# First layer of a four-layer kernel: group norm's inverse root as one power on GpSimd, mixing products in two banks, the first key part later

## The diff under test

The mixing product goes to two banks: the 128 outputs of the first four mixes are computed first (`maa`); the 32 outputs of the fifth (`maab`) are split, one contraction block ahead of the `mix` products and one between the second and third of them. The fifth `mix` product moves behind `dec2`. Of the key part K0, the first half moves from ahead of the `mix` products to behind `dec1`, and the second half from among them to behind the fourth spread product; K1 runs whole after the fifth spread. In y1 the bonus product comes first and the reads last. The group norm's inverse root was ScalarE's Sqrt, a VectorE reciprocal and one Newton step; it becomes one `pow` on GpSimd. GpSimd takes over the two first `low_part` operations and a seventh read from VectorE; VectorE takes one of the three additions of `mix` from GpSimd. ScalarE issues the two loads of `w0` before it waits for `cols`, and no longer touches Sqrt's table. Bank pins follow.

```diff
--- before.py
+++ after.py
@@ -152,10 +152,11 @@
     def pinned(owner, **at):
         return [(name, owner, pin) for name, pin in at.items()]
 
-    p = norm("a", (4, 5)) + pinned("s", maa=0) + [(f"mix{f}", "v", n + 1) for n, f in enumerate(MIX_ORDER[:4])]
-    p += pinned("s", K0=5) + [(f"mix{MIX_ORDER[4]}", "v", 0)] + pinned("s", dec1=1, k=2) + pinned("w", dec2=6) + pinned("s", v=3) + pinned("r", r=7)
-    p += pinned("v", vb0=4, vb1=5, vb2=0, vb3=1, vb4=2) + pinned("s", K1=3) + pinned("v", vb5=4)
-    p += pinned("s", g=5) + pinned("v", bonus=0, vb6=1, vb7=2) + pinned("s", K2=3, V0=4) + pinned("v", y0=5, y1=0, var=6)
+    p = norm("a", (4, 5)) + pinned("s", maa=0) + [(f"mix{f}", "v", n + 1) for n, f in enumerate(MIX_ORDER[:2])]
+    p += pinned("s", maab=6) + [(f"mix{f}", "v", n + 3) for n, f in enumerate(MIX_ORDER[2:4])] + pinned("s", dec1=1, k=2)
+    p += pinned("w", dec2=6) + [(f"mix{MIX_ORDER[4]}", "v", 0)] + pinned("s", v=3) + pinned("r", r=7)
+    p += pinned("v", vb0=4, vb1=1, vb2=0, vb3=2) + pinned("s", K0=5) + pinned("v", vb4=4) + pinned("s", K1=3) + pinned("v", vb5=1)
+    p += pinned("s", g=5) + pinned("v", bonus=0, vb6=2, vb7=4) + pinned("s", K2=3, V0=1) + pinned("v", y0=5, y1=0, var=6)
     p += pinned("s", V1=7, K3=0) + pinned("v", rs=1) + pinned("s", K4=2) + tokens("wo", (3, 4)) + pinned("s", V2=5, K5=6)
     p += norm("f", (7, 0)) + pinned("s", V3=1) + pinned("v", kk=2) + pinned("s", rr=3) + tokens("fv", (4, 5)) + pinned("s", K6=6, V4=7, K7=0)
     p += norm("b", (6, 2)) + fill('b', 3) + tokens("ao", (4, 5), "s") + norm("c", (6, 2)) + tokens("co", (4, 5), "s") + norm("d", (6, 1))
@@ -335,7 +336,7 @@
         def wide(ap, n, shape):
             return ap.unsqueeze(n).broadcast_to(shape)
 
-        POOL_READS = 6
+        POOL_READS = 7
         turns = BankTurns(bank_plan(), ps, S("bank_full"), {"v": S("bank_free_v"), "s": S("bank_free_s"), "w": S("scan"), "r": S("read_v")},
                           {"dec2": EC * S0, "r": EC * S0 // 2 - POOL_READS})
         LN = {n: k for k, n in enumerate("afbcdghi")}
@@ -739,22 +740,30 @@
                 pe.matmul(ps[:, NB - 1, 0:T], ident[:, :], still[:, :], start=True, stop=True)
 
             pe.wait_ge(S("maa_in"), 48)
-            bank = turns.open(pe, "maa")
-            for k in range(EC):
-                pe.wait_ge(S("t1"), k + 1)
-                pe.matmul(bank[:, 0:T], maa_w1[:, k, 0:P], t1[:, k, :], start=(k == 0), stop=(k == EC - 1), skip_group_check=True)
-                m = pe.matmul(bank[0:RANK, T:2 * T], maa_w1[:, k, P:MIX * RANK], t1[:, k, :], start=False, stop=(k == EC - 1),
-                              skip_group_check=True)
-            turns.close(m)
-            pe_part(pe, "K0", (0,))
-            pe.wait_ge(*turns.emptied("maa"))
-            for n, f in enumerate(MIX_ORDER):
-                if n == 4:
-                    pe_part(pe, "K0", (1,))
+            bank, bank_b = turns.open(pe, "maa"), turns.open(pe, "maab")
+
+            def mixing_b(k):
+                m = pe.matmul(bank_b[0:RANK, 0:T], maa_w1[:, k, P:MIX * RANK], t1[:, k, :], start=(k == 0), stop=(k == EC - 1))
+                if k == EC - 1:
+                    turns.close(m)
+
+            def mix(f):
                 w, r = (maa_w2a, RANK * f) if f < 4 else (maa_w2b, 0)
                 src = xx1a if f < 4 else xx1b
                 pe_channels(pe, turns.open(pe, f"mix{f}"), lambda k, e: w[r:r + RANK, e * P:(e + 1) * P],
                             lambda k: src[r:r + RANK, :], kc=1)
+
+            for k in range(EC):
+                pe.wait_ge(S("t1"), k + 1)
+                m = pe.matmul(bank[:, 0:T], maa_w1[:, k, 0:P], t1[:, k, :], start=(k == 0), stop=(k == EC - 1))
+            turns.close(m)
+            mixing_b(0)
+            pe.wait_ge(*turns.emptied("maa"))
+            mix(MIX_ORDER[0])
+            mix(MIX_ORDER[1])
+            mixing_b(1)
+            mix(MIX_ORDER[2])
+            mix(MIX_ORDER[3])
 
             def mix_ready(f):
                 pe.wait_ge(S("x5"), MIX_ORDER.index(f) + 1)
@@ -771,6 +780,7 @@
             for k in range(EC):
                 m = pe.matmul(bank[0:DEC, 0:T], dec_w1[:, k, :], mixed(1)[:, k, :], start=(k == 0), stop=(k == EC - 1))
             turns.close(m)
+            pe_part(pe, "K0", (0,))
             pe.wait_ge(S("w0_in"), 16)
             project("k", 0, W0.index('Wk'))
 
@@ -793,7 +803,8 @@
                     else:
                         pe.wait_ge(S("read_v"), n - POOL_READS + 1)
                     for j in range(2 * i, 2 * i + 2):
-                        pe.matmul(bank[:, 0:T], centre[:, j, :], st[:, e, j, 0:T], start=(j == 0), stop=False)
+                        m = pe.matmul(bank[:, 0:T], centre[:, j, :], st[:, e, j, 0:T], start=(e == 0 and j == 0), stop=(e == 1 and j == S0 - 1))
+                return m
 
             def read_end(e, bank):
                 pe.wait_ge(*turns.emptied("bonus"))
@@ -801,15 +812,17 @@
 
             pe.wait_ge(*turns.emptied("dec1"))
             pe_channels(pe, turns.open(pe, "dec2"), lambda k, e: dec_w2[:, e * P:(e + 1) * P], lambda k: d1[:, :], kc=1)
+            pe.wait_ge(*turns.emptied("maab"))
+            mix(MIX_ORDER[4])
             project("v", 2, W0.index('Wv'))
             pe.wait_ge(S("w0r_in"), 16)
             project("r", 3, W0.index('Wr'))
             pe.wait_ge(S("spread_set"), 1)
             for n in range(4):
                 spread(n)
-            pe_part(pe, "K1", (0,))
+            pe_part(pe, "K0", (1,))
             spread(4)
-            pe_part(pe, "K1", (1,))
+            pe_part(pe, "K1")
             spread(5)
             project("g", 4, W0.index('Wg'))
             pe.wait_ge(S("centre_in"), 16)
@@ -831,8 +844,9 @@
             pe_part(pe, "V0", (1,))
             read_end(0, bank_y0)
             bank = turns.open(pe, "y1")
-            read_pairs(1, bank, range(4))
-            read_end(1, bank)
+            pe.wait_ge(*turns.emptied("bonus"))
+            pe.matmul(bank[:, 0:T], centre[:, S0, :], bv[:, 1, :], start=True, stop=False)
+            turns.close(read_pairs(1, bank, range(4)))
             pe_part(pe, "V1", (0,))
             pe.wait_ge(S("consts_in"), 16)
             bank = turns.open(pe, "var")
@@ -880,10 +894,11 @@
             pe_part(pe, "K7")
 
         def act_layer0(s):
+            s.wait_ge(S("x_in"), 16)
+            s.dma_start(z_a[:, 0:2 * EC * E], d['w0'][:, 0:2 * EC * E]).then_inc(S("w0_in"), 16)
+            s.dma_start(z_a[:, 2 * EC * E:4 * EC * E], d['w0'][:, 2 * EC * E:4 * EC * E]).then_inc(S("w0r_in"), 16)
             s.wait_ge(S("cols_in"), 16)
             s.activation(warm[:, :], cols[:, 0:1], ACT.Tanh)
-            s.dma_start(z_a[:, 0:2 * EC * E], d['w0'][:, 0:2 * EC * E]).then_inc(S("w0_in"), 16)
-            s.dma_start(z_a[:, 2 * EC * E:4 * EC * E], d['w0'][:, 2 * EC * E:4 * EC * E]).then_inc(S("w0r_in"), 16)
             act_norm(s, "a", 'a_ln1_w', 'a_ln1_b')
             s.wait_ge(S("ident_in"), 16)
             s.activation(spread_v.rearrange("p d (h j) -> p d h j", j=S0),
@@ -892,9 +907,9 @@
             s.wait_ge(S("ctx_in"), 16)
             s.activation(ctx_hi[:, :, :], ctxT[:, :, :], ACT.Copy).then_inc(S("ctx_hi"), 1)
             bank = turns.wait_full(s, "maa")
-            s.activation(xx1a, bank[:, 0:T], ACT.Tanh)
-            turns.done(s.activation(xx1b, bank[0:RANK, T:2 * T], ACT.Tanh), "maa")
-            act_part(s, "K0")
+            turns.done(s.activation(xx1a, bank[:, 0:T], ACT.Tanh), "maa")
+            bank = turns.wait_full(s, "maab")
+            turns.done(s.activation(xx1b, bank[0:RANK, 0:T], ACT.Tanh), "maab")
             bank = turns.wait_full(s, "dec1")
             turns.done(s.activation(d1, bank[0:DEC, 0:T], ACT.Tanh), "dec1")
             act_rows(s)
@@ -906,14 +921,15 @@
                  .then_inc(S("w_exp"), 1)
             s.wait_ge(S("w_exp"), EC)
             s.activation(two(decay), rkvw["w"], ACT.Exp, scale=-1.0).then_inc(S("w_done"), 1)
-            act_split(s, 0)
             bank = turns.wait_full(s, "v")
             s.activation(v_hi[:, :, :], two(bank), ACT.Copy).then_inc(S("v_hi"), 1)
-            act_split(s, 1)
+            act_split(s, 0)
             s.wait_ge(S("v_lo"), EC)
             turns.done(s.activation(rkvw["v"], two(bank), ACT.Copy), "v")
             turns.wait_full(s, "r")
             s.activation(rkvw["r"], two(received), ACT.Copy).then_inc(S("r_out"), 1)
+            act_split(s, 1)
+            act_part(s, "K0")
             act_part(s, "K1")
             bank = turns.wait_full(s, "g")
             turns.done(s.activation(gate, two(bank), ACT.Silu), "g")
@@ -930,14 +946,11 @@
 
             gate_scaled(0)
             gate_scaled(1)
-            s.activation(warm[:, :], ident[:, 0:1], ACT.Sqrt)
             act_part(s, "K2")
             act_split(s, 2)
             act_part(s, "V0")
             squared(0)
             squared(1)
-            s.wait_ge(*turns.emptied("var"))
```

(22 more changed lines are left out.)

## The computation

```python
def _L0_xattn_ref(x, state, ln1_w, ...):
    xn = _ln(x, ln1_w, ln1_b)                       # x: 4 x 64 x 256
    sx = _token_shift(xn, state[:, i1])
    xxx = jnp.tanh((xn + sx * maa_x) @ maa_w1).reshape(b, l, 5, 1, EXTRA_MAA)
    xxx = jnp.matmul(xxx, maa_w2).reshape(b, l, 5, E)
    x5 = xn[:, :, None] + sx[:, :, None] * (maa_stack + xxx)
    w = jnp.exp(-jnp.exp(time_decay + jnp.tanh(x5[:, :, 1] @ decay_w1) @ decay_w2))
    r, k, v = x5[:, :, 3] @ Wr.T, x5[:, :, 0] @ Wk.T, x5[:, :, 2] @ Wv.T
    g = jax.nn.silu(x5[:, :, 4] @ Wg.T)
    # over the 64 tokens, for each of 32 heads of 8 x 8:
    def step(s, rkvw):
        a = k_t[:, :, :, None] * v_t[:, :, None, :]
        out = jnp.einsum('bhk,bhkd->bhd', r_t, u * a + s)
        return (a + w_t[:, :, :, None] * s, out)
    ...
    att = ((a4 - m) * jax.lax.rsqrt(var + EPS)).reshape(b, l, E) * gn_w + gn_b
    x = x + att * g @ Wo.T
    xn2 = _ln(x, ln2_w, ln2_b); sx2 = _token_shift(xn2, state[:, i0])
    rr = jax.nn.sigmoid((xn2 + sx2 * ffn_maa_r) @ ffn_Wr.T)
    kk = jnp.square(jax.nn.relu((xn2 + sx2 * ffn_maa_k) @ ffn_Wk.T))
    return x + rr * (kk @ ffn_Wv.T)
...
# _L1: self-attention, cross-attention and MLP; _L2: two cross-attentions over the context
#      (16 heads of 128: keys and values of the context are 16 slices each) and an MLP;
# _L3: attention of latents over tokens, RMS norm, MLP
```

## Baseline

| | before |
|---|---|
| time, median of 3 runs | 371.51 us |
| profiled execution: its time, its span | 371.15 us, 368.9 us (slowest core 369.1 us) |
| PE busy | 361.5 us, 98% of the span |
| weight load / DVE / ACT / POOL busy | 83% / 56% / 53% / 40% |
| chain that ended last | PE 85%, DVE 10%, issue 2%, ACT 1%, DMA 1% |
| granted clock | 1.0 on every core |
| PE's named waits in the whole span | largest 1.2 us (for the first memset), then 0.6 us at the mixing product, then 0.5 us and less |
| VectorE busy from 25 to 40 us | 15.00 us of 15 |
| DMA share from 5 to 30 us | 0.90 to 1.06 |

### One profiled run, no edit

One profiled execution on the slowest core, in us unless ns is written; L12 is line 12 of the kernel. 1 busy time (PEld: TensorE's weight loads), 2 busy tenths in 40 slices (PEclk: granted clock), 3 DMA queues, 4 the chain that ended last, 5 costly groups with the idle time before them and its releaser, 6 DMA issues.

```text
span 368.9 us, 6846 instructions; the slowest of 8 cores (368.7 to 369.1 us)
## 1 busy us (share of the span) xinstructions
PE 361.5 (98%) x2450; PEld 306.4 (83%) x2450; DVE 205.4 (56%) x539; ACT 196.1 (53%) x479; POOL 148.8 (40%) x178
## 2 busy tenths in 40 slices
PE   8999999999999999999999999999999999999997
PEld 5588898988868887889789999878999998887776
DVE  4589656479826886302345656534665654128930
ACT  3256234468933898251656655442756652527833
POOL 2235233653322662342347756552658745000010
PEclk9999999999999999999999999999999999999999
DMA  6999835711210500039993000075000000000000
GB/s 169 295 307 242 278 87 125 219 36 56 84 59 0 144 4 0 2 112 290 339 324 132 1 3 0 2 206 166 0 3 1 2 0 2 0 0 2 4 2 14
DMA packets 9381, 34.21 MB, mean 93 GB/s; under 512 B 1058, under 2 KB 2180, under 8 KB 7428
## 3 DMA queue, kind: packets, MB, share of 16 engines
q1 hardware_dynamic: 9060, 32.72, 29.4%
q10 hardware_dynamic: 288, 1.05, 1.2%
HBM read 33.64 MB, written 0.13 MB: 92 GB/s over the span
## 4 chain that ended last, share of the span: by engine, by line
PE 85%; DVE 10%; issue 2%; ACT 1%; DMA 1%; SPq 0%; ACTq 0%
PE ps L1650 8%; PE ps L1630 7%; PE ps L403 7%; PE ps L1661 6%; PE ps L1611 5%; PE ps L651 5%; PE ps L1641 4%; PE ps L628 3%; PE ps L380 3%; DVE z_a L1414 3%; PE ps L1186 2%; DVE z_a L1009 2%; PE ps L2051 2%; PE ps L1238 2%; PE ps L1200 2%
## 5 line engine op out<-in xcount | busy, mean ns | idle before, releaser
L1848 POOL TENSOR_TENSOR z_a<-z_a,z_w 128x512 f32<-128x512 f32 x32 | 33.2, 1039 | 45.4 <-DVE z_w L1782 45.4
L1716 ACT ACTIVATE z_a<-ps,z_w 128x257 f32<-128x257 f32 x64 | 29.8, 471 | 18.7 <-DVE z_w L1774 18.7
L1725 ACT ACTIVATE z_a<-ps 128x512 f32<-128x512 f32 x32 | 19.1, 597 | 30.1 <-PE ps L1641 30.1
L1630 PE MATMUL ps<-kv_zone,z_w 128*128 128x257 f32 x128 | 33.2, 382 | 0.2
L607 POOL TENSOR_TENSOR w_lo<-z_s,w_hi 128x512 fp32r<-128x512 f32 x22 | 28.1, 1279 | 13.0 <-ACT w_hi L602 5.3
L1650 PE MATMUL ps<-z_a,kv_zone 128*128 128x256 f32 x128 | 33.0, 380 | 0.0
L1792 DVE TENSOR_SCALAR w_hi<-ps,cols 128x256 fp32r<-128x256 f32 x32 | 15.5, 484 | 27.4 <-PE ps L1650 27.4
L1774 DVE TENSOR_REDUCE z_w<-ps 128x2 f32<-128x514 f32 x32 | 22.2, 693 | 13.5 <-PE ps L1630 13.5
L1323 ACT ACTIVATE z_a<-z_a 128x256 f32<-128x256 f32 x64 | 27.8, 500 | 0.7 <-DVE z_a L1414 0.5
L1630 PEld LDWEIGHTS ps<-kv_zone,z_w 128*128 128x128 f32 x128 | 22.0, 190 | 2.8 <-DVE z_w L1765 1.0
L1405 DVE SCALAR_TENSOR_TENSOR ps<-ps,z_a 128x512 f32<-128x512 f32 x32 | 21.1, 694 | 5.2 <-PE ps L1186 5.2
(11 more groups left out here) (278 smaller groups left out, 919.8 us busy)
## 6 DMA issues: line engine op xcount, KB each, us to landing
z_s<-wkv_dram SPq DMA_DIRECT2D x32, 256.0 KB, 3.8
z_w<-w_dram SPq DMA_DIRECT2D x2, 1024.0 KB, 7.7
z_s<-wq_dram SPq DMA_DIRECT2D x1, 2048.0 KB, 10.5
z_a<-wo_dram SPq DMA_DIRECT2D x1, 2048.0 KB, 17.9
z_a<-wq_dram SPq DMA_DIRECT2D x1, 2048.0 KB, 14.0
z_w<-wo_dram SPq DMA_DIRECT2D x1, 2048.0 KB, 19.6
z_a<-fc_dram SPq DMA_DIRECT2D x2, 1024.0 KB, 23.6
z_s<-l_w_dram SPq DMA_DIRECT2D x2, 1024.0 KB, 12.1
```

The source lines that it names most:

```text
L1630: m = pe.matmul(ps[:, 2 * (h % 2) + q, 0:KEYS], qT[(h // 2) % 2][:, h % 2, q * P:(q + 1) * P], kT[a][:, h, :], start=True, stop=True)
L1716: m = s.activation(pr[h % 2][:, q, :], ps[:, 2 * (h % 2) + q, 0:KEYS], ACT.Exp, bias=small["neg"][h % 2][:, q:q + 1], accum_out=small["sum ...
L1848: g.tensor_tensor(part, part, wide(small["inv"][h % 2], 2, [P, TC, T]), ALU.mult).then_inc(S("l2_norm"), 1)
```

## Forecast, written ahead of the run

TensorE, busy 98% of the span, was taken as the bound. Terms 0.9 + 0.4 - 0.3 - 0.2 gave plus 0.8 us, rounded down for fillers to 372.1 us, range 370.7 to 373.4 us.

## On the chip

New time over old: 1.048, so slower.

The changed kernel takes 389.35 us, against 371.51 us before: the ratio is 1.048 (95% interval 1.046 to 1.051), slower by 17.8 us, outside the forecast range of 370.7 to 373.4 us. Some executions of the kernels here (one of four of either kernel: 429.1 and 445.5 us) have cores at a granted clock near 0.81 for a long stretch; the medians count them (without it the changed kernel's is 389.19 us), the ratios and the table's other rows leave them out, and where all executions of a run had such cores, only its cores at a clock of 1.0 are compared.

What follows compares the result with a forecast made beforehand.

Steps and rivals of the forecast that it cites:

- The root lies beside TensorE's fillers.: Group norm in the first layer: removing square root, reciprocal and Newton step, under 2 us, lies beside TensorE's filler work.
- If the mixing weights queue behind all of it, the chain starts 2.3 us later, 374.4 us.: First layer's start: mixing weights wait behind 1 MB of early projection weights taking 4.1 us; strongest way to clearly slower time.
- Plus 0.9 us for four mix products in two pairs: Mix products: a full-height matmul between second and third makes two pairs of about 1.1 us, adding 0.9 us.
- plus 0.3 us for the tanh: Before the mix products: half the small product, about 0.55 us, replaces the 1.13 us key half covering the tanh.
- Relief of VectorE pays only where TensorE waits.: First layer: no TensorE matmuls are removed, so lighter other engines help only at its waits; 0.3 us given back.

Runs made afterwards that it cites:

- the power and the 18 extra matmuls: Changed kernel with the two `w0` loads put back and the power kept, plus 18 overwritten fp32 matmuls on TensorE ahead of its wait for the power: 380.90 us.

## Afterwards

### Why the prediction was wrong

The kernel went from 371.51 to 389.35 us, and two parts of the change are shown to cause it. **The main part, 11.5 us, is the replacement of the group norm's inverse root by one power on GpSimd**: with the old root put back alone the kernel took 377.82 us. The power over 128x64 took 10.54 us, and TensorE waited 8.1 us for it on every core. **The other part, 6.1 us, is the earlier issue of the projection weights on ScalarE's queue**: with those two loads put back alone it took 383.29 us. With both put back it took 374.09 us, and every core that kept the full clock took 368.3 to 369.9 us in span, as before. The 2.5 us or so that remain come from single cores that lost the full clock for a while, and why they do stays open.

- **"The root lies beside TensorE's fillers."** The prediction took the group norm's root to be free, because TensorE has products of a later layer to do meanwhile (the fillers). This is the step that failed worst. The prediction priced what was taken away (square root, reciprocal and Newton step, 1.7 us from 45.1 to 46.8 us in the trace of the kernel before) and gave the new instruction no price. The page before had the same operation on 128x1, sixteen times, at 0.55 to 0.63 us:

```profile
L365 POOL TENSOR_TENSOR rstd<-mv,minus_half 128x1 f32<-128x1 f32 x16 | 9.0, 566 | 33.7 <-DVE mv L353 33.7
```

Read as the price per instruction, it looked harmless; with 10.54 us for 64 columns it comes to 0.16 us for each further column, an estimate from these two sizes ((10.54 - 0.55) / 63). The fillers between the variance product and the transposes cover about 3.5 us. Of the 11.5 us, about 8 us are the wait itself. The lower clock behind the wait is 2.4 us: 383.29 us fell to 380.90 us when TensorE was kept busy through it. The rest fits a third effect, 1.3 us, that was found in the traces and has no run of its own: without the square root in the program, a table load of 1.28 us stands directly before the first exponentials of the next layer, where TensorE waits 1.3 us for them; with the root put back it doesn't.

- **"If the mixing weights queue behind all of it, the chain starts 2.3 us later, 374.4 us."** The danger of the early loads was seen, under the wrong transfer and as an unlikely case. The mixing weights came in time, but for 0.5 us on one core. What came late was `ctxT` (7.2 to 9.7 us after its issue instead of 4.1 to 4.9 us; 4.3 to 5.3 us with the two loads put back) and the decay weights (8.3 to 10.5 us instead of 4.3 to 6.3 us). The forecast did not ask what stands in ScalarE's order behind the wait for `ctxT`: the tanh, which every later product needs. With the old root in place, moving that copy behind the tanh took 3.5 us off (377.82 to 374.32 us), and then TensorE waited up to 2.4 us for the decay weights. The DMA share was already 0.90 to 1.06 from 5 to 30 us, so 1 MB sent earlier had to be paid for by what was needed sooner. The Trainium skill, page "DMA: Bandwidth & Descriptors", section "Queues, rings and completion order", says that a DMA engine takes turns, packet by packet, between the queues that have work; `ctxT`, issued 0.1 us ahead of the first of these loads on the other queue and landing 5 us later than before, agrees.

- **A wait was priced at its own length.** The prediction counted each wait as the time it lasts, as in its 2.3 us for late weights. TensorE's waits of 3.9 and 8.1 us were each followed by a stretch at half clock (granted clock 0.50, the 1.2 GHz level): after the first it lasted until about 22 us, in which pairs of mix products took 2.08 us instead of 1.14 us. Two cores of the changed kernel part the wait from the clock: one waited 1.9 us there, kept the full clock and took 381.9 us, another waited 2.0 us, fell to 0.50 and took 386.2 us. So some 4 us hung on the clock, more than on the wait. Even a wait of 2.0 us at 7.6 us, on one core of the kernel with both parts put back, was followed by about 10 us at 0.50 and made that core 5.5 us longer. The Trainium skill, page "TensorE: Matmul & The Clock Gate", section "What's actually happening", says that the share of clock pulses let through follows how busy the array has recently been. The fall behind each of these waits agrees; behind the first the clock rose again only after some 8 us of unbroken work.

- **"Plus 0.9 us for four mix products in two pairs, plus 0.3 us for the tanh."** The pairing was read rightly: 16 records took 1.17 us together, and 8 took 1.14 us, twice. That is the overlap of different row groups which the Trainium skill, page "TensorE: Matmul & The Clock Gate", section "The mechanism", describes. By these figures the pairs come to 1.1 us more, and by the prediction's own 1.1 us for a pair to 1.0 us, not 0.9. But it is not on the path. With the four together again, the decay product waited 1.70 us for VectorE's addition, and the cores at full clock took 368.9 to 369.7 us, no less. The tanh's 0.3 us never showed either: with both parts put back, the first pair followed the small product at once on cores at full clock.

- **"Relief of VectorE pays only where TensorE waits."** This held: with both harmful parts undone, VectorE's lighter load, the seventh read on GpSimd and the later key part left the cores that kept the full clock at the span of before.

### What to carry to other kernels

Price the instruction that is put in, not only the ones that are taken out, and price it at its own shape: the power on GpSimd was cheap on one column and took over 10 us on 64. Before a load is sent earlier on a busy set of DMA engines, list the transfers needed in that stretch and look, in every engine's order, for what stands behind the wait for each. Where TensorE is the bound, look also at how long it stays at the lower clock behind a wait, and at where ScalarE's table loads go when a function leaves the program.

### What the runs showed that was not expected

- `pow` on GpSimd: 0.55 us for 128x1, 10.54 us for 128x64.
- Two waits of TensorE that differed by 0.1 us (1.9 and 2.0 us) left one core at full clock and the other at half clock for about 10 us; the spans differ by 4.3 us.
- Taking the square root away from ScalarE left one table load fewer, but put one of 1.28 us where TensorE waited 1.3 us for it; before, all of them were hidden. The Trainium skill, page "ScalarE: Activation LUTs", section "What ACT_TABLE_LOAD costs", gives about 1283 ns for the load and 1380 ns more for a drain; the trace agrees with the first figure, while the exponentials began 1.30 us after the start of the load, so the drain is not seen here.
- Small variants of the same order differ in how often single cores lose the full clock for a while: one core in five of eight executions with both parts put back, none in any of the four executions with the power and the 18 extra matmuls, though the start of both programs is the same. Why the first is disturbed more often stays open.
